# Layer 1 with two-step VectorE and GpSimd operations, five groups turned by TensorE and three by DMA, and a 256-column accumulator

### What is the reference?

```python
# x: (8192, 256) f32, adj: (8192, 8192) f32, about 0.4% of it nonzero
def _L0_gnn_ref(inputs, adj, H_v):
    scores = jnp.squeeze(inputs @ H_v, -1)
    mask = adj != 0.0
    logits = jnp.where(mask, adj * scores[None, :], neg)
    m = jnp.max(logits, axis=1, keepdims=True)
    e = jnp.where(mask, jnp.exp(logits - m), 0.0)
    s = jnp.sum(e, axis=1, keepdims=True)
    return (e / jnp.where(s > 0, s, 1.0)) @ inputs

def _L1_gnn_ref(x, adj, W):
    A_hat = adj + jnp.eye(adj.shape[0], dtype=adj.dtype)
    d_inv_sqrt = jnp.sum(A_hat, axis=1) ** (-0.5)
    return jax.nn.relu((d_inv_sqrt[:, None] * A_hat * d_inv_sqrt[None, :]) @ (x @ W.T))

x = _layernorm(x + _L0_gnn_ref(x, adj, L0_gnn_H_v))
x = _layernorm(x + _L1_gnn_ref(x, adj, L1_gnn_W))
```

### What was edited?

Mark, mask and scale take two steps (2048 columns) at once, so `absent` grows to 2048 columns of PSUM and `turned` shrinks to one buffer. TensorE turns steps 0, 2, 4, 6 and 7, the DMA steps 1, 3 and 5; each kind has places of its own, three and two. Three 256-column matmuls per tile add into one 256-column accumulator, so the second addition of the block's end goes. Lookaheads move by a step, and each slot of `y` has a semaphore of its own that the store's DMA raises.

```diff
-    EXP_AHEAD, HIGH_AHEAD, LOW_AHEAD, DMA_AHEAD, PE_AHEAD, PSUM_LOW_AHEAD = 6, 5, 4, 3, 3, 2
-    HIGHS = 3
+    EXP_AHEAD, HIGH_AHEAD, LOW_AHEAD, DMA_AHEAD, PE_AHEAD, PSUM_LOW_AHEAD = 6, 6, 5, 4, 3, 3
+    BY_PE, BY_DMA = [0, 2, 4, 6, 7], [1, 3, 5]
+    PE_PLACES, DMA_PLACES = 3, 2
...
-        turned = [ctx.enter_context(nc.psum_tensor(f"turned{i}", [P, GROUP], F32)) for i in range(2)]
+        turned = ctx.enter_context(nc.psum_tensor("turned", [P, GROUP], F32))
-        absent = ctx.enter_context(nc.psum_tensor("absent", [P, GROUP], F32))
+        absent = ctx.enter_context(nc.psum_tensor("absent", [P, 2 * GROUP], F32))
...
+        def await_place(eng, r, off, k, kinds, places):
+            i = kinds.index(k) - places
+            back, i = divmod(i, len(kinds))
+            if not static_below(r, number(r, off) + back, 0):
+                eng.wait_ge(multiplied, STEPS * number(r, off + back) + kinds[i] + 1)
+                return True
+            return False
...
             def scale(r, off, t, k):
...
-                elif k % 2 == 0:
-                    pool.wait_ge(pe_turned, PAIRS * number(r, off) + k // 2 + 1)
                 else:
-                    await_dma_turned(pool, r, off, k)
+                    last = max(i for i in BY_PE if i <= k + 1)
+                    pool.wait_ge(pe_turned, pe_piece(r, off, last) + 1)
+                    if k + 1 in BY_DMA:
+                        await_dma_turned(pool, r, off, k + 1)
                 pool.wait_ge(adj_summed, PAIRS * number(r, o) + k // 2 + 1)
-                pool.tensor_tensor(chunk(o + 1, k), chunk(o, k), scores[:, k * GROUP:(k + 1) * GROUP],
-                                   ALU.mult).then_inc(scaled, 1)
+                pool.tensor_tensor(chunk(o + 1, k, 2), chunk(o, k, 2),
+                                   scores[:, k * GROUP:(k + 2) * GROUP], ALU.mult).then_inc(scaled, 1)
...
-                dve.tensor_scalar(absent[:, :], chunk(off, k), 0.0, MASKED, ALU.is_equal, ALU.mult
+                dve.tensor_scalar(absent[:, :], chunk(off, k, 2), 0.0, MASKED, ALU.is_equal, ALU.mult
...
-                dve.tensor_tensor_reduce(chunk(off, k), chunk(off + 1, k), absent[:, :], 1.0, 2 * MASKED,
-                                         ALU.add, ALU.max,
-                                         step_max[:, u, k:k + 1]).then_inc(masked, 1)
+                dve.tensor_tensor_reduce(chunk(off, k, 2), chunk(off + 1, k, 2), absent[:, :], 1.0,
+                                         2 * MASKED, ALU.add, ALU.max,
+                                         pair_max[:, u, k // 2:k // 2 + 1]).then_inc(masked, 1)
...
             def turn(r, off, k):
-                m = PAIRS * number(r, off) + k // 2
-                pe.wait_ge(exp_done, m + 1)
-                if not static_below(r, m, 2):
-                    pe.wait_ge(lo_ready, m - 1)
+                pe.wait_ge(exp_done, PAIRS * number(r, off) + k // 2 + 1)
+                if not static_below(r, pe_piece(r, off, k), 1):
+                    pe.wait_ge(lo_ready, pe_piece(r, off, k))
...
-                        pe.matmul(acc[off % 2][:, :], wT_hi[:, k % RING, tile],
-                                  x_parts[:, j, :, :].rearrange("p a d -> p (a d)"),
-                                  start=(j == 0), stop=(j == NB - 1), skip_group_check=True)
-                        mm = pe.matmul(acc[off % 2][:, D:2 * D], wT_lo[:, k % RING, tile],
-                                       x_parts[:, j, 0, :], start=False, stop=(j == NB - 1),
-                                       skip_group_check=True)
+                        for weights, part in ((hi, 0), (hi, 1), (lo, 0)):
+                            mm = pe.matmul(acc[off % 2][:, 0:D], weights[:, tile],
+                                           x_parts[:, j, part, :],
+                                           start=(j == 0 and weights is hi and part == 0),
+                                           stop=(j == NB - 1 and weights is lo),
+                                           skip_group_check=True)
```

More of the change, by code:

```diff
@@ L87, in attention_layer @@
         logits = sb("logits", [P, SLOTS, N], F32)
-        high = sb("high", [P, HIGHS, GROUP], F16)
-        wT_hi = sb("wT_hi", [P, RING, GROUP], F16)
-        wT_lo = sb("wT_lo", [P, RING, GROUP], F16)
+        high = sb("high", [P, len(BY_DMA), GROUP], F16)
+        dma_hi = sb("dma_hi", [P, DMA_PLACES, GROUP], F16)
+        dma_lo = sb("dma_lo", [P, DMA_PLACES, GROUP], F16)
+        pe_hi = sb("pe_hi", [P, PE_PLACES, GROUP], F16)
+        pe_lo = sb("pe_lo", [P, PE_PLACES, GROUP], F16)
         y = sb("y", [P, SLOTS, ROW], F32)
-        step_max = sb("step_max", [P, SLOTS, STEPS], F32)
+        pair_max = sb("pair_max", [P, SLOTS, PAIRS], F32)
         pair_exp_sum = sb("pair_exp_sum", [P, SLOTS, PAIRS], F32)
@@ L101, in attention_layer @@
         factor = sb("factor", [P, SLOTS], F32)
-        carrier = sb("carrier", [P, STEPS], F32)
+        carrier = sb("carrier", [P, PAIRS], F32)
         tail_carrier = sb("tail_carrier", [P, 1], F32)
@@ L108, in attention_layer @@
         x_all = logits[:, 1:3, :].rearrange("p a (t d) -> p (a t) d", d=D)
-        early = wT_lo[:, :, :].rearrange("p a j -> p (a j)").bitcast(F32)
+        early = dma_lo[:, :, :].rearrange("p a j -> p (a j)").bitcast(F32)
         h_row = early[:, 0:D]
@@ L155, in attention_layer @@
         low_ready = sem("low_ready")
-        dma_turned = [sem(f"dma_turned{i}") for i in range(RING)]
+        dma_turned = [sem(f"dma_turned{i}") for i in range(DMA_PLACES)]
         carried = sem("carried")
@@ L164, in attention_layer @@
         y_ready = sem("y_ready")
-        y_stored = sem("y_stored")
-        y_free = sem("y_free")
+        y_free = [sem(f"y_free{i}") for i in range(SLOTS)]
         X_PARTS = [(-3, 5), (-3, 7), (-2, 3), (-2, 5)]
-        TAIL_STEPS = 7
-        TAIL = {(1, 0): (0,), (1, 1): (1,), (2, 1): (2,), (3, 0): (3,), (3, 1): (4,),
-                (4, 1): (5,), (5, 0): (6,), (5, 1): (7,)}
+        TAIL_STEPS = 6
+        TAIL = {(1, 0): (0,), (1, 1): (1,), (2, 1): (2,), (3, 0): (3,), (4, 1): (4,),
+                (5, 0): (5,), (5, 1): (6,)}
         def number(r, off):
@@ L194, in static_below, with dma_piece, pe_piece, dma_place @@
             return isinstance(r, int) and g < n
+        def dma_piece(r, off, k):
+            return len(BY_DMA) * number(r, off) + BY_DMA.index(k)
+        def pe_piece(r, off, k):
+            return len(BY_PE) * number(r, off) + BY_PE.index(k)
+        def dma_place(off, k):
+            return dma_piece(0, off, k) % DMA_PLACES
+        def pe_place(off, k):
+            return pe_piece(0, off, k) % PE_PLACES
+        def await_place(eng, r, off, k, kinds, places):
[5 more added lines that the diff above has]
+            return False
         def await_dma_turned(eng, r, off, k):
-            eng.wait_ge(dma_turned[k % RING], 32 * (2 * number(r, off) + k // RING + 1))
+            rounds = UNROLL * len(BY_DMA) // DMA_PLACES * r + dma_piece(0, off, k) // DMA_PLACES
+            eng.wait_ge(dma_turned[dma_place(off, k)], 32 * (rounds + 1))
         def chunk(off, k, n=1):
@@ L208, in high_place @@
         def high_place(off, k):
-            return high[:, (PAIRS * off + k // 2) % HIGHS, :]
+            return high[:, BY_DMA.index(k), :]
         block = ctx.enter_context(nc.Block())
@@ L215, in _ @@
         def _(sp):
-            sp.sem_inc(y_free, SLOTS)
+            for i in range(SLOTS):
+                sp.sem_inc(y_free[i], 16)
             def load(r, off, c):
@@ L244, in store @@
                 sp.dma_start(y_rows[bass.ds(number(r, off) * P, P), :],
-                             y[:, off % SLOTS, :]).then_inc(y_stored, 16)
+                             y[:, off % SLOTS, :]).then_inc(y_free[off % SLOTS], 16)
             def turn(r, off, k):
-                sp.wait_ge(low_ready, PAIRS * number(r, off) + k // 2 + 1)
+                sp.wait_ge(low_ready, dma_piece(r, off, k) + 1)
                 sp.sem_inc(carried, 1)
-                g = STEPS * number(r, off) + k
-                if not static_below(r, g, RING):
-                    sp.wait_ge(multiplied, g - RING + 1)
+                if await_place(sp, r, off, k, BY_DMA, DMA_PLACES):
                     sp.sem_inc(carried, 1)
-                for to, of in ((wT_hi, high_place(off, k)), (wT_lo, low_place(off, k))):
-                    sp.dma_start_transpose(to[:, k % RING, :].rearrange("p (t i) -> p t i", i=P), of
-                                           ).then_inc(dma_turned[k % RING], 16)
+                u = dma_place(off, k)
+                for to, of in ((dma_hi, high_place(off, k)), (dma_lo, low_place(off, k))):
+                    sp.dma_start_transpose(to[:, u, :].rearrange("p (t i) -> p t i", i=P), of
+                                           ).then_inc(dma_turned[u], 16)
             def period(r, off, t):
@@ L262, in period @@
                     o, there, kk = ahead(off, t, k, DMA_AHEAD)
```

(96 more changed lines are left out.)

2 lines of the change are left out of this document (1 added, 1 removed).

### What does the profiler show before the change?

One profiled execution on the slowest core, in us unless ns is written; L12 is line 12 of the kernel. 1 busy time (PEld: TensorE's weight loads), 2 busy tenths in 40 slices (PEclk: granted clock), 3 DMA queues, 4 the chain that ended last, 5 costly groups with the idle time before them and its releaser, 6 DMA issues. The chain is left out here.

```text
span 3352.2 us, 51323 instructions
## 1 busy us (share of the span) xinstructions
PE 3063.2 (91%) x16644; PEld 2234.7 (67%) x16644; DVE 2453.7 (73%) x4415; ACT 2128.7 (64%) x2225; POOL 1804.2 (54%) x1078
## 2 busy tenths in 40 slices
PE   0798989899989898989899799999999999999998
PEld 0565555555555555555555588888888888888887
DVE  7999999899989998989998574455555445454444
ACT  5888888888888888888888454334344444444343
POOL 4999999999999999999998000000000000000000
PEclk9999999999999999999999899999999999999999
DMA  6899999999999999999998665555555555555553
GB/s 240 210 246 232 244 233 242 230 245 232 236 232 242 231 244 223 245 230 244 236 247 196 221 244 194 197 210 195 198 201 199 195 196 200 195 194 190 200 201 120
DMA packets 667782, 730.07 MB, mean 218 GB/s; under 512 B 551856, under 2 KB 601456, under 8 KB 601456
## 3 DMA queue, kind: packets, MB, share of 16 engines
q1 hardware_dynamic: 667504, 726.54, 75.2%
HBM read 575.28 MB, written 16.94 MB: 177 GB/s over the span
## 5 line engine op out<-in xcount | busy, mean ns | idle before, releaser
L570 PE MATMUL acc<-x_parts,wT_hi 128*128 128x512 f16 x4096 | 1378.2, 386 | 168.9 <-DMA wT_lo<-logits 148.8
L304 POOL TENSOR_TENSOR logits<-logits,scores 128x1024 f32<-128x1024 f32 x512 | 1215.5, 2399 | 95.8 <-ACT logits L339 72.8
L856 DVE TENSOR_TENSOR edges_lo<-edges,edges_hi 128x1024 fp32r<-128x1024 f32 x512 | 627.9, 1226 | 689.8 <-ACT edges_hi L779 688.8
L573 PE MATMUL acc<-x_parts,wT_lo 128*128 128x256 f16 x4096 | 1131.1, 276 | 0.6 <-issue 0.6
L779 ACT ACTIVATE edges_hi<-edges 128x1024 fp32r<-128x1024 f32 x512 | 543.0, 1061 | 853.9 <-PE a_acc L962 825.2
L570 PEld LDWEIGHTS acc<-x_parts,wT_hi 128*128 128x128 f16 x4096 | 405.7, 99 | 668.3 <-DMA wT_lo<-logits 174.8
L956 PE MATMUL a_acc<-edges_hi,support 128*128 128x512 f32 x2048 | 800.9, 391 | 20.4 <-DVE support L848 20.4
L959 PE MATMUL a_acc<-edges_lo,support 128*128 128x512 f32 x2048 | 797.7, 390 | 0.0
L962 PE MATMUL a_acc<-edges_hi,support 128*128 128x512 f32 x2048 | 797.6, 389 | 0.0
L748 POOL MEMSET passed<- 128x1 f16 x240 | 24.9, 104 | 1288.9 <-DMA edges<-in_adj_turned 1288.9
L439 DVE TENSOR_SCALAR absent<-logits 128x1024 f32<-128x1024 f32 x512 | 626.7, 1224 | 49.2 <-issue 31.4
(11 more groups left out here) (77 smaller groups left out, 1354.9 us busy)
## 6 DMA issues: line engine op xcount, KB each, us to landing
logits<-in_adj SPq DMA_DIRECT2D x256, 1024.0 KB, 5.3
edges<-in_adj_turned SPq DMA_DIRECT2D x256, 1024.0 KB, 4.6
y_rows<-y SPq DMA_DIRECT2D x64, 130.0 KB, 5.0
y_in<-y_rows SPq DMA_DIRECT2D x16, 520.0 KB, 3.9
x_again<-y_rows SPq DMA_DIRECT2D x16, 520.0 KB, 5.5
logits<-in_x SPq DMA_DIRECT2D x4, 2048.0 KB, 17.4
y<-in_x SPq DMA_DIRECT2D x64, 128.0 KB, 5.0
out<-y SPq DMA_DIRECT2D x16, 512.0 KB, 3.0
```

What stands on the lines that cost most here:

```text
L304: pool.tensor_tensor(chunk(o + 1, k), chunk(o, k), scores[:, k * GROUP:(k + 1) * GROUP], ALU.mult).then_inc(scaled, 1)
L570: pe.matmul(acc[off % 2][:, :], wT_hi[:, k % RING, tile], x_parts[:, j, :, :].rearrange("p a d -> p (a d)"), start=(j == 0), stop=(j == NB ...
L573: mm = pe.matmul(acc[off % 2][:, D:2 * D], wT_lo[:, k % RING, tile], x_parts[:, j, 0, :], start=False, stop=(j == NB - 1), skip_group_chec ...
L856: dve.tensor_tensor(low[:, k % RING, :], edges[:, k // 2 % PLACES, k % 2 * GROUP:(k % 2 + 1) * GROUP], high[:, k % RING, :].bitcast(F32), ...
```

### How fast was the old version?

| what | value |
|---|---|
| median of 3 runs | 3352.87 us |
| profiled execution, its own time | 3353.98 us |
| its span in the profile | 3352.2 us |
| PE, DVE, ACT, POOL busy, share of the span | 91%, 73%, 64%, 54% |
| mark (L439), 1024 columns, DVE | 512 times, mean 1224 ns |
| mask with maximum (L447), 1024 columns, DVE | 512 times, mean 1218 ns |
| addition of an accumulator half (L491), DVE, 1000 to 1500 us | 18 times, mean 480 ns |
| PE waiting in the multiplication (L570) for the transposing DMA | 122.4 us in 83 waits |
| ACT waiting in the row sum (L339) for the load | 217.6 us in 119 waits |

### What was expected?

GpSimd was taken to bound the first layer at 27.8 us a block; afterwards TensorE's 25.3 us plus about 1 us of waiting gives 26.3 us, saving 1.5 us times 64 blocks, 96 us: 3257 us, range 3195 to 3335 us.

### Faster or slower?

New time over old: 0.9904, so faster.

| what | before | after |
|---|---|---|
| median | 3352.57 us (5 runs) | 3316.75 us (5 runs, 3315.88 to 3318.09) |
| ratio to before, 95% interval | | 0.9904, 0.9889 to 0.9919 |
| span of the profiled execution | 3352.2 us | 3314.4 us |
| start of the second layer's matmuls | 1890.3 us | 1852.9 us |

A forecast was written before the change was run, and what follows sets the result against it.

The forecast's parts named there:

- GpSimd bounds it, at 27.8 us a block: First layer before the change: GpSimd's eight products of 2.38 us and four splits of 2.15 us make 27.6 us.
- The DMA is close behind, at a share of 0.95: First layer: loads about 11.6 us a block plus four turned groups 14.8 us; with three groups about 22.7 us.
- The moved group takes 2.4 us off GpSimd: First-layer block: one split of four leaves GpSimd, which then needs 8 x 2.34 + 3 x 2.15 = 25.2 us.
- VectorE needs 24.4 us: First-layer block: from 25.4 us, less 0.16 us on each of eight merges, 0.6 and 0.48 us, plus a 1.22 us split.
- Three 256-column matmuls cost what 512 and 256 did: TensorE, first layer: 0.325 us a tile, 20.8 us a block; with five turns of 0.9 us, 25.3 us.
- The single buffer costs TensorE about 1 us a block: Turns wait for VectorE's previous split; a 2.4 us mask or mark stands between steps 6 and 7, and 7 and 0.
- The fear that all five turns would lock in this way, at 3430 us: Slower case, chance 0.11: five rounds through TensorE, ScalarE and VectorE of 5.5 us each, near 29 us a block.
- 26.3 us, 1.5 us less, times 64: 96 us: Final sum: a first-layer block falls from 27.8 to 26.3 us, over 64 blocks, giving 3257 us.

### Why the kernel got only 1.0% faster, and which step of the prediction missed

The kernel gained 1.0% because the 2.0% that the other parts of the change gave were half taken back by one part: the fifth of a block's eight groups, which TensorE took over from GpSimd and the DMA, closes a circle of waits through one PSUM buffer, and a block takes 26.69 us. The forecast of 2.9% also left out the ends of the loop, 0.4 us a block. A chain of four kernels, each with one more part of the change, shows what each part gave:

| kernel | ratio to before | this part |
|---|---|---|
| before, without SyncE's stop at the row store | 0.9908 | 0.9% faster |
| and new lookaheads, separate places, split ahead of product on GpSimd, 256-column accumulator | 0.9838 | 0.7% faster |
| and mark, mask and product on 2048 columns, one PSUM buffer | 0.9798 | 0.4% faster |
| and the fifth group turned by TensorE: the whole change | 0.9904 | 1.1% slower |

The largest gain is the smallest part of the diff. In the kernel before, SyncE, which issues the loads and the transposing DMAs, stood about 4.9 us in each block until the row store had landed. Without that stop alone GpSimd, the full engine, waited 22 us less in 1200 us, and the kernel took 3319.86 us against 3350.70 us. The intervals are 0.2 points to each side, so the 0.4% is only just clear of them. What the parts give in another order was not measured.

The fifth group takes back as much as the other parts gave beyond that. Moving it to TensorE costs 31 us by the medians. Its price is a circle of waits: TensorE has one PSUM buffer to turn into, so the turn of step 7 waits 1.08 us for VectorE's split of step 6, and VectorE comes to that split late, behind a 2.29 us mark and a 0.48 us addition. With two of VectorE's splits moved ahead in its program, and no work changed, a steady block fell from 26.69 to 25.64 us, TensorE was busy for all of it, and the kernel took 3271.38 us, 0.9742 of before.

Point by point:

- "GpSimd bounds it, at 27.8 us a block" was half right. A block that runs undisturbed takes 27.00 us, GpSimd full. The mean of 27.80 us falls to 27.31 us without SyncE's stop, and the other 0.3 us are the ends of the loop of six blocks; the prediction looked for neither. GpSimd's idle time in the rows was small, 17 us in 500, but on the engine that is the bound all of it counts.
- "The DMA is close behind, at a share of 0.95" misled. With four groups still on the DMA and its share at 1.03, ScalarE waited 11 us for loads where it had waited 190, and the kernel was 31 us faster than with three groups there. What made the landings late is open: with SyncE's stop alone removed, 161 of the 190 us stayed. They went with the new lookaheads, places and order on GpSimd, which no run takes apart.
- "The moved group takes 2.4 us off GpSimd" was right as a term of work, and worth nothing in this kernel, since the circle of waits sets 26.69 us, more than the 26.42 us that a full GpSimd needs with four splits. Only with VectorE's splits reordered did five groups beat four, 0.9742 against 0.9798; four groups with a reordered VectorE were not run.
- "VectorE needs 24.4 us" was too low: in a steady block it is busy for 25.64 us, as before (25.66 us). The terms given add up to 24.3 us, and two of them were too large. A wide mark starts 2.20 us before the next operation and a narrow one 1.14 us, so merging two saves 0.07 us, not 0.16; the dropped addition frees 0.39 us, not 0.48, since it overlaps its neighbour. So VectorE is as busy as TensorE, and has about 1 us a block to spare and not 2. How much of the circle comes from that no run shows.
- "Three 256-column matmuls cost what 512 and 256 did" held: 0.328 against 0.325 us a tile, 0.2 us a block.
- "The single buffer costs TensorE about 1 us a block" held, at 1.08 us, but all of it between steps 6 and 7; between 7 and 0 TensorE has no gap. The fear that all five turns would lock in this way, at 3430 us, did not come true.
- "26.3 us, 1.5 us less, times 64: 96 us" is the step that failed, in two terms. TensorE's own work is 25.6 us and not 25.3, and with the wait the steady block is 26.69 us. And the ends of the loop were put at nothing: 27.8 us was a mean that holds them, while 26.3 us was a sum of work and one wait. The changed kernel takes 2.9 us longer at each end of its loop of six blocks (intervals of 29.1 to 30.0 us), 26 us in nine ends, 0.4 us a block. Mean against mean the gain is 27.80 - 27.11 = 0.69 us a block, 41 us, of which 4 us are lost at the kernel's start and at the last blocks.

At these ends the profile puts 2 to 3 us of idle time on both TensorE and VectorE down to "issue", waiting for nothing that it shows, once every six blocks:

```profile
782.56 0.39 PE L594 MATMUL acc<-x_parts,pe_hi 128*128 128x256 f16 x2 [2.22 <-issue]
```

The queues that the profile calls "instruction" are busier there. These are their packets, MB and share, first in the steady block of 743.69 to 770.37 us, then in the next, of 770.37 to 799.44 us, with the loop's end:

```profile
q8 instruction: 2, 0.03, 0.5%
q14 instruction: 1, 0.01, 0.1%
...
q8 instruction: 4, 0.07, 0.9%
q14 instruction: 6, 0.05, 0.5%
```

In each of the nine ends the last such packet before TensorE went on landed 0.1 to 0.3 us earlier. So an engine that waits for its next instructions is the likely cause. The Trainium skill, "Runtime: NRT & Kernel Launch", section "Instruction fetch mechanics", says that a taken branch to code outside the window held near the engine has to fetch it first; the place of the gaps and of the packets agrees with that. The loop's length was not varied, so this cause is argued and not shown.

The accumulator's width stays open at this size: with the 512-column accumulator and its second addition put back, the ratio is 0.9905, and the steady block 0.18 us longer.

### What carries over to other kernels?

Look at what the engine that issues DMAs waits for before judging the DMA to be saturated; a wait for a small store in its program stands in front of every load behind it. Here it cost 0.9%, and was cheap to remove. When engines share a single buffer, write down what stands in front of the releasing instruction in its engine's program, and move the release ahead of long work that nobody waits for. Add up an engine's operations by the distance between their starts, since neighbours overlap and their durations add up to too much. And compare a block's sum with an undisturbed block, not with the mean: take the intervals of one instruction that runs once a block, and treat the long ones as a term of their own.

### What did the runs show of the hardware?

- A GpSimd product of 128x2048 f32 took 4555 to 4600 ns and one of 128x1024 took 2369 to 2399 ns, so merging two saves 0.1 to 0.2 us. The Trainium skill, "GPSIMD Engine Reference", section "3.1 Elementwise — side-by-side cycle accounting", gives 4497 ns for a tensor_tensor add of 2048 f32 elements; the product here agrees with it to 1 to 2%.
- The DMA engines showed a busy share of 1.03 (as the profile counts it) at 247 GB/s, with four groups turned by the DMA and 2048-column operations, and ScalarE waited for loads only 11 us in 1200.
- A wide VectorE operation on 128x2048 f32 was followed by the next after 2.20 us and one on 128x1024 after 1.14 us, though the records give 2.29 and 1.22 us: neighbours overlap by about 0.08 us.
- The stop at the end of the loop grew when the block got shorter: with VectorE's splits reordered, blocks of 25.64 us stand beside intervals of 30.0 to 32.1 us at each loop end. With GpSimd full (2048-column operations, four groups turned by the DMA, blocks of 26.42 us), the block behind a loop end mostly was shorter than the usual, 24.2 to 26.2 us, and made up for a part of it.
